# Self-attention over groups of 512 tokens: attention of one group beside the projections of the next, in 32x32 tiles

**Profile.** The page is one execution under the profiler, slowest core; times in us unless marked ns, Lnnn a source line. Parts: engine busy times, 40 slices in busy tenths (PEclk is TensorE's granted clock), DMA queues, the critical chain, the costliest instruction groups (busy, mean ns, idle before and its releaser), DMA issues. The chain is left out here.

```text
span 2518.9 us, 78087 instructions
## 1 busy us (share of the span) xinstructions
PE 2402.2 (95%) x30240; PEld 2157.3 (86%) x30240; DVE 1576.0 (63%) x4482; ACT 1332.3 (53%) x3106; POOL 767.6 (30%) x579
## 2 busy tenths in 40 slices
PE   4989999999999999999999999999978999999998
PEld 3779999999999999999999999999967777777776
DVE  8636666666666666666666666666655456645545
ACT  3336565565565655655656556555545434434342
POOL 5032333423324334233243332332412122211222
PEclk8999999999999999999999999999979999999999
DMA  4431212212112112121121221211221101111001
GB/s 138 150 118 60 80 54 62 74 54 74 61 61 71 58 61 75 56 75 58 61 75 54 68 68 54 80 56 61 71 98 55 42 10 51 50 50 50 0 34 51
DMA packets 80063, 162.42 MB, mean 64 GB/s; under 512 B 9476, under 2 KB 25860, under 8 KB 80004
## 3 DMA queue, kind: packets, MB, share of 16 engines
q1 hardware_dynamic: 80004, 161.59, 19.3%
HBM read 136.39 MB, written 25.17 MB: 64 GB/s over the span
## 5 line engine op out<-in xcount | busy, mean ns | idle before, releaser
L173 POOL TENSOR_TENSOR split_lo<-raw,split_hi 128x512 fp32r<-128x512 f32 x256 | 324.8, 1291 | 1115.2 <-DVE raw L157 1093.3
L962 PE MATMUL b_ps<-split_hi,wk_hi 128*128 128x256 f32 x1024 | 292.7, 286 | 10.3 <-PEq L198 10.3
L962 PE MATMUL b_ps<-wv_hi,split_hi 128*128 128x256 f32 x1024 | 294.4, 287 | 0.0
L962 PE MATMUL b_ps<-wv_lo,split_hi 128*128 128x256 f32 x1024 | 287.7, 281 | 0.0
L962 PE MATMUL b_ps<-wv_hi,split_lo 128*128 128x256 f32 x1024 | 287.5, 281 | 0.0
L962 PE MATMUL b_ps<-split_hi,wk_lo 128*128 128x256 f32 x1024 | 287.1, 280 | 0.0
L962 PE MATMUL b_ps<-split_lo,wk_hi 128*128 128x256 f32 x1024 | 286.7, 280 | 0.0
L677 ACT ACTIVATE b_sm<-b_sm,b_low 128x257 f32<-128x257 f32 x512 | 254.1, 499 | 40.5 <-DVE b_low L751 40.5
L686 ACT ACTIVATE b_sm<-b_sm,b_rinv 128x256 f32<-128x256 f32 x512 | 218.9, 499 | 90.1 <-DVE b_rinv L766 90.1
L173 POOL TENSOR_TENSOR split_lo_rest<-sums,split_hi_rest 128x512 fp32r<-128x512 f32 x192 | 263.0, 1401 | 0.0
L652 ACT COPY b_m<-b_ps 128x512 f32<-128x512 f32 x128 | 75.0, 586 | 314.3 <-PE b_ps L962 314.3
(11 more groups left out here) (205 smaller groups left out, 6445.7 us busy)
## 6 DMA issues: line engine op xcount, KB each, us to landing
raw<-ctx_dram SPq DMA_DIRECT2D x128, 514.0 KB, 4.1
b_mask_raw<-mask_dram SPq DMA_DIRECT2D x256, 64.2 KB, 1.9
raw<-x_scratch SPq DMA_DIRECT2D x16, 1024.0 KB, 6.0
a_x<-x_dram SPq DMA_DIRECT2D x8, 1024.0 KB, 5.2
b_qt<-q_scratch SPq DMA_DIRECT2D x64, 128.0 KB, 2.0
b_x<-x_dram SPq DMA_DIRECT2D x32, 256.0 KB, 4.4
x_scratch<-b_x SPq DMA_DIRECT2D x32, 256.0 KB, 2.0
out_dram<-raw SPq DMA_DIRECT2D x7, 1024.0 KB, 4.5
```

The source lines that it names most:

```text
L173: pool.tensor_tensor(w["x_lo"][par][i], w["x_sum"][i], w["x_hi"][par][i].bitcast(F32), ALU.subtract).then_inc(w["x_lo_done"], 1)
L962: last = pe.matmul(bank(i)[:, a, :], one[:, d, rows], two[:, d, :], start=(n < 4 and (a, d, k) == (0, 0, 0)), stop=((a, d, k) == (1, 1, 2) ...
```

**Old kernel.**

| | before |
|---|---|
| device time, median of 3 | 2521.83 us |
| the profiled execution | 2520.83 us, span 2518.9 us |
| TensorE busy | 2402.2 us (95%) |
| VectorE busy | 1576.0 us (63%) |
| ScalarE busy | 1332.3 us (53%) |
| GpSimd busy | 767.6 us (30%) |
| TensorE busy from 1950 to 2450 us | 468.6 of 500 us |
| VectorE busy from 1950 to 2450 us | 270.5 of 500 us |
| one product block of stage 3 and the four transposes behind it, start to start (2225.72 to 2228.95) | 3.23 us |
| four transposes of 128x128, in the same stretch | 0.60 us |
| one small matmul of the cross-attention stage, mean length: scores (line 989), values (line 1019) | 387 ns, 199 ns |
| exp and mask of one tile in stage 3 (128x512) | 0.60 us, 0.69 us |
| layer norm of 512 tokens on VectorE, 23 instructions by their mean lengths (4 x 0.680 + 4 x 0.157 + 0.908 + 0.170 + 9 x 0.162 + 4 x 0.543) | 8.1 us |

**Computes.**

```python
x = x + _L0_xattn_ref(_layernorm(x), ctx_1024, ctx_1024, mask, ...)   # stages 1 and 2
x = x + _L0_attn_ref(_layernorm(x), Wqkv, Wout)                       # stage 3
x = x + _L0_ffn_ref(_layernorm(x), W, b, logits, u)                   # stage 3

def _L0_attn_ref(x, Wqkv, Wout):        # x: 128 batches, 32 tokens, 512; 16 heads of 32
    q, k, v = split_heads(einsum('btd,ed->bte', x, Wqkv))
    scores = clip(einsum('bhtd,bhsd->bhts', q, k) * SCALE, -10.0, 10.0)
    scores = scores + triu(full((t, t), -1e9), k=1)
    out = einsum('bhts,bhsd->bhtd', softmax(scores, axis=-1), v)
    return einsum('btd,ed->bte', merge_heads(out), Wout)

def _L0_ffn_ref(x, W, b, logits, u):
    idx = argmax(log_softmax(logits) - log(-log(u)))
    return einsum('btd,de->bte', x, W[idx]) + b[idx]
```

**Patch.** Stage 3 is made a pipeline in which `step(s)` does the projections of group s, the attention and the output projection of group s-1 and the FFN of group s-2; there is one step more, and the loop holds two steps. q, k, v and the residual have two buffers. q is kept dense; scores, values and sums are matmuls of 32 rows and 32 columns of weights, with 32 moving columns (128 for the sums). The block-diagonal buffers, their zeroing, the copies `spread` and `o_out` and the multiply on GpSimd are gone; `divide` on VectorE writes the reciprocal and multiplies the values from PSUM by it. Order and waits on all engines are new.

```diff
-        qb = sb("qb", [P, C, TILES * BT, P])
-        k, v = w["v"][:], sb("v", [P, TILES, D])[:]
-        ex = sb("ex", [P, H, S])
-        pr = (sb("pr", [P, H, P]), xn3.rearrange("p t (h q) -> p (t h) q", q=P))
-        rden = sb("rden", [P, 2, SUP])
-        ot = sb("ot", [P, 2, C, P])
+        q = [sb(f"q{k}", [P, C, SUP]) for k in range(2)]
+        k = [sb(f"k{k}", [P, C, SUP]) for k in range(2)]
+        v = [sb("v0", [P, TILES, D]), w["v"]]
+        ex = sb("ex", [P, HG, P])
+        ot = sb("ot", [P, TILES, C, P])
...
-        PROJ, TRN, SC, OT, DEN = (0, 1), (2, 3), (4, 5), (6, 2), (7, 3, 4, 5)
+        PROJ, TRN, AT = (0, 1), (2, 3), 4
+        SCORES, VALUES, SUMS = slice(0, P), slice(2 * P, 3 * P), slice(3 * P, 4 * P)
...
-        def spread(copy, b, t):
-            r = slice(b * S, (b + 1) * S)
-            return copy(pr[t % 2][r, :, r], ex[r])
         def steps(eng, step):
-            step(0, prev=False)
-            step(1)
-            with eng.Fori(2, NSUP - 1) as s:
-                step(s)
-            step(NSUP - 1, more=False)
+            step(0, 0, attend=False, feed=False)
+            step(1, 1, feed=False)
+            with eng.Fori(1, NSUP // 2 - 1) as i:
+                step(i * 2, 0)
+                step(i * 2 + 1, 1)
+            step(NSUP - 2, 0)
+            step(NSUP - 1, 1, more=False)
+            step(NSUP, 0, project=False, more=False)
...
-                for t in range(TILES):
-                    pool.wait_ge(den_done, s * 16 + (4 * t + 4))
-                    pool.wait_ge(o_raw, s * 4 + (t + 1))
-                    o = ot[:, t % 2].rearrange("p c q -> p (c q)")
-                    pool.tensor_tensor(o, o, rden[:, t % 2],
-                                       ALU.mult).then_inc(o_done, 1)
-                    o_low(t)
...
+                def exps(t):
+                    if not attend:
+                        return
+                    act.wait_ge(sc_mm, a * 4 + (t + 1))
+                    wait(act, pv_mm, a * 4 + t)
+                    act.activation(ex[:], ps[:, AT:AT + 4, SCORES], ACT.Exp).then_inc(exp_done, 1)
...
+                exps(0)
+                evac(0)
+                evac(1)
+                evac(2)
+                exps(1)
+                evac(3)
+                if not attend:
+                    self_weight_high(act, w, 3)
+                high3(0)
+                evac(4)
+                high3(1)
+                evac(5)
+                high3(2)
+                exps(2)
+                evac(6)
+                high3(3)
+                evac(7)
+                if not attend:
+                    self_weight_high(act, w, 4)
+                exps(3)
+                evac(8)
+                o_high(0)
+                evac(9)
+                o_high(1)
+                evac(10)
+                o_high(2)
+                evac(11)
                 if more:
-                    for c in range(C - 1):
-                        high(s + 1, c, t2_mm, t2_hi, xt2_hi, qkv_mm, s * 12 + 12)
...
+                def by_batch(columns):
+                    return ps[:, AT:AT + 4, columns].rearrange("p b (g q) -> p b g q", q=S)
+                def divide(t):
+                    if not attend:
+                        return
+                    o = ot[:, t].rearrange("p g (b q) -> p b g q", q=S)
+                    dve.wait_ge(pv_mm, a * 4 + (t + 1))
+                    wait(dve, o_lo, a * 4 - 4 + (t + 1))
+                    for b in range(BT):
+                        i = dve.reciprocal(o[:, b], by_batch(SUMS)[:, b])
+                    i.then_inc(inv_done, 1)
+                    dve.wait_ge(inv_done, a * 4 + (t + 1))
+                    for b in range(BT):
+                        i = dve.tensor_tensor(o[:, b], by_batch(VALUES)[:, b], o[:, b], ALU.mult)
+                    i.then_inc(o_done, 1)
...
+                if project:
+                    ln3()
+                    mask(0)
+                else:
+                    mask(0)
+                    ln3()
+                if not attend:
+                    ln2()
                     self_weight_low(dve, w, 3)
                     self_weight_low(dve, w, 4)
-                if prev:
...
+                def attention_ready(a, n):
+                    if n == 0:
+                        pe.wait_ge(qkv_evac, a * 12 + 12)
+                        wait(pe, o_done, a * 4)
+                    else:
+                        pe.wait_ge(clipped, a * 4 + n)
+                        wait(pe, o_done, a * 4 + (n - 1))
+                def attention(a, p, n):
+                    if n < TILES:
+                        for g in range(C):
+                            for j in range(HG):
+                                r = slice(j * DK, (j + 1) * DK)
+                                for b in range(BT):
+                                    at = slice(n * P + b * S, n * P + (b + 1) * S)
+                                    i = pe.matmul(ps[b * S:(b + 1) * S, AT + j, g * S:(g + 1) * S],
+                                                  k[p][r, g, at], q[p][r, g, at], start=True, stop=True)
+                        i.then_inc(sc_mm, 1)
+                    if n == 0:
+                        return
+                    t = n - 1
                     for g in range(C):
                         for b in range(BT):
-                            i = pe.matmul(ps[b * S:(b + 1) * S, SC[t % 2], g * P:(g + 1) * P],
-                                          k[:, g, t * P + b * S:t * P + (b + 1) * S], qb[:, g, t * BT + b, :],
+                            keys = slice(b * S, (b + 1) * S)
+                            for j in range(HG):
+                                f = g * P + j * DK
+                                pe.matmul(ps[j * DK:(j + 1) * DK, AT + b, 2 * P + g * S:2 * P + (g + 1) * S],
+                                          v[p][keys, t, f:f + DK], ex[keys, j, g * S:(g + 1) * S],
                                           start=True, stop=True)
-                    i.then_inc(sc_mm, 1)
-                if prev:
-                    pe.wait_ge(t3_lo, s * 4)
+                    for b in range(BT):
+                        keys = slice(b * S, (b + 1) * S)
+                        for j in range(HG):
+                            i = pe.matmul(ps[j * DK:(j + 1) * DK, AT + b, SUMS], ones[keys, :], ex[keys, j, :],
+                                          start=True, stop=True)
+                    i.then_inc(pv_mm, 1)
+                def attend_tile(n):
+                    if attend:
+                        attention(a, 1 - par, n)
+                def ready(n):
+                    return (lambda: attention_ready(a, n)) if attend else None
+                def turn3(c):
+                    if feed:
+                        turn_chunk(s - 2, c, xn3, xn3_done, t3_mm, t3_lo)
...
+                project_block(0)
+                project_block(1)
+                project_block(2, ready(1))
+                attend_tile(1)
+                project_block(3)
+                turn3(0)
+                project_block(4)
+                turn3(1)
+                project_block(5, ready(2))
+                turn3(2)
+                attend_tile(2)
+                project_block(6)
+                turn3(3)
+                project_block(7)
+                feed_tile(0)
+                feed_tile(1, ready(3))
+                attend_tile(3)
+                feed_tile(2)
+                feed_tile(3)
+                project_block(8, ready(4))
+                attend_tile(4)
+                project_block(9)
+                project_block(10)
+                project_block(11)
                 for t in range(TILES):
-                    if t == 3:
-                        pe.wait_ge(qkv_evac, s * 12 + 12)
-                        scores(0)
-                    if prev:
-                        tile_product(s - 1, t, xt3_hi, xt3_lo, 4, ffn_mm, y_done, qkv_evac, s * 12 + 12)
-                    if more:
-                        turn_chunk(s + 1, t, xl, xn2_done, t2_mm, t2_lo)
-                def values(n):
-                    t, g = n // 4, n % 4
-                    if g == 0:
-                        pe.wait_ge(pr_act, s * 12 + (3 * t + 3))
-                        pe.wait_ge(pr_dve, s * 4 + (t + 1))
-                        wait(pe, o_raw, s * 4 + (t - 1))
-                        if t == 1 and more:
-                            pe.wait_ge(t2_lo, s * 4 + 8)
-                    for j in range(HG):
-                        r = slice(j * DK, (j + 1) * DK)
-                        m = pr[t % 2][:, g * HG + j, :]
-                        pe.matmul(ps[r, OT[t % 2], g * P:(g + 1) * P],
-                                  v[:, t, g * P + j * DK:g * P + (j + 1) * DK], m, start=True, stop=True)
-                    for j in range(HG):
-                        r = slice(j * DK, (j + 1) * DK)
-                        m = pr[t % 2][:, g * HG + j, :]
```

(241 more changed lines are left out.)

192 lines of the change are left out of this document (57 added, 135 removed).

**Estimate beforehand.** The prediction took TensorE to bound the self-attention stage, with attention waiting for itself. Its terms, -52 + 5 + 14 + 10 = -23 us and 3 us more from the first group, gave 2522 - 26 = 2496 us, between 2472 and 2524.

**Outcome.** Change in run time: +3.5%.

The change makes the kernel slower: 2608.72 us (median of 4 runs, 2606.6 to 2612.93) against 2521.57 us for the kernel before on the same chips, a ratio of 1.0349 (95% interval 1.0331 to 1.0367). That is 87 us more.

The account below looks back on a forecast made before the run.

Parts of the forecast that it names:

- the price of the attention on TensorE: Self-attention stage: 1,152 records a group at 9.5 ns cost 11 us against 10.4 us before, 5 us more over eight groups.
- the forecast's rival: Attention records take 18 ns, set by weight loads; 21 us a group, kernel about 2570 us; slower by over 0.2%: 0.14.
- records at half pace behind ScalarE's copy: After the value products' wait, eight records take 0.44 against 0.24 us; removing this saves 2.5 us a group, 20 us.
- 52 us saved: Self-attention stage: 25.7 us copy wait, most of 8.4 us for low halves and 20 us half pace go, about 52 us.
- the added step without projections: Last pipeline step: no projections to hide VectorE's 34 us of work, so about 10 us is exposed.
- 3 us off for the first group: Start of the self-attention stage: the first group's attention no longer stands alone, saving 3 us more.
- The two waits named as removed: Self-attention stage: value products' wait for ScalarE's copy, 25.7 us, and most of 8.4 us for the low halves, go.
- The predicted stalls of 2 us a step: VectorE's divide holds up the eighth product about 1.3 us, a layer norm the third about 0.5; 14 us in all.

**Why the prediction was wrong.**

The forecast was 2496 us, 26 us faster; the kernel takes 2608.72 us, 87 us slower than the 2521.57 us of before.

**The main cause: bursts of small matmuls use up TensorE's instructions faster than they are fetched.** The change turns 384 attention records (the trace has two for each fp32 matmul) a group into 1,152, each with its own weight load, and runs most of them in bursts of 288. In the changed kernel they run at 8 to 9 ns, an instruction every 4 to 5 ns, while the queue that brings instructions delivers packets of 16 KB (about 256 instructions) some 3.5 us apart when they follow closely. In the middle of every burst of 288, after 111 to 261 records, TensorE stops, mostly for about 2 us, where the program has no wait: 24 stops and 48.2 us at the line of the value products alone, and 69 us in all of waits that no other engine's work ended (the profile calls them issue). Each of the 29 stops in the value products and sums ends 2.3 to 2.9 us after an instruction packet began.

With the same matmuls, cut into pieces of at most 128 records with a product block of 2.8 us between them, the kernel took 2552.53 us, 56 us less; its middle steps took 76.2 us each against 84.3 us, with under 1 us of such stops. That the tile shape is not the reason is shown by the same bursts in tiles of 128 rows: 48.8 us in 24 stops. That the fetch as such is not the reason either is shown by the kernel before with its loop written out, so that instructions are fetched all the time (22 packets against 1 in the same 340 us): 2523.04 us. No run changed the speed of the fetch itself; that the stops are missing instructions rests on these runs and on the packets' times. The Trainium skill, page "Runtime: NRT & Kernel Launch", section "Instruction fetch mechanics", says that the fetch is hidden because an engine issues an instruction only about every 20 cycles; here the trace has records with their loads 8.4 ns apart and 48.2 us of stops, and the measurement decides.

**The step that failed** is the price of the attention on TensorE: 9.5 ns a record, 11 us a group, 5 us more over eight groups, with no term for how the instructions arrive. The pace of a record was about right, 8.4 ns, and the forecast's rival, in which the weight loads slow every record to 18 ns, was wrong. What was missing is that this pace was read from a burst of 64 records in the cross-attention stage (0.76 us), and that it doesn't hold through a burst of 288: on top of the 5 us came 68.8 us of waits called issue, 7.7 us of them behind the loop's jump. The forecast had the number of records, 1,152 against 384, and never asked how the instructions arrive; the loss was not a slower record but a stop between records.

**The half clock was counted as a gain and came back as a cost.** The forecast took 20 us off for records at half pace behind ScalarE's copy, 2.5 us in each of eight groups. That was too much from the start: one group was read, but the kernel before has only 23 us at the lower clock (1.2 instead of 2.4 GHz) in the whole stage, so no more than about 12 us could come back (an estimate: at half pace, half of the time is lost). The waits for that copy did go, but the 23 us became 149 us: behind one stop of 2.2 us, eight products in a row started about 0.43 us apart instead of 0.23 us. By an estimate from the starts of the 208 products at the lower clock, this cost some 37 us, beside the 69 us of stops; before it was 1 us. It came for the most part with the stops: with the bursts in pieces it was 70 us at the lower clock. And it is the smaller loss: with the same bursts in tiles of 128 rows the stops stayed, the lower clock was granted for 63 us only, and the one run took 2598.01 us, 10.7 us less.

With the bursts in pieces, the five middle steps together gained 8 us over before (381.0 against 389.2 us); the forecast's sum, 52 us saved less 5 and 14 over eight groups, would have been some 20 us for five. Part of the difference is the attention itself: in the kernel with the pieces it costs about 14.4 us of TensorE's time a step instead of the 11 forecast. (The starts around the three pieces lie 1.54, 1.01 and 1.43 us apart instead of 0.23, and 0.1 us more goes behind each piece: 3.6 us a tile, four tiles.)

**The last step was mis-sized.** The forecast gave 10 us for the added step without projections, in which VectorE's work has no products to run beside, and took 3 us off for the first group. Filling and emptying the pipeline cost 35.4 us more than before (181.8 against 146.4 us) in the changed kernel, and still 33 us with the bursts in pieces. The last step took 66.3 us, with TensorE busy for 45.51 us at a mean clock of 0.74, for about 36 us of work at the full pace (eight product blocks of 2.8 us, four sets of transposes, 11.5 us of attention); in it TensorE waited 9.3 us for VectorE and 11.4 us for instructions. VectorE's work was seen (34 us forecast, 39.8 us measured), but most of it was taken as running beside TensorE. The two take turns for part of it (exp, mask, values, divide, low halves, tile by tile): with the bursts in pieces and without the last step's sixteen reciprocals that step fell from 69.5 to 61.2 us and the kernel by 4 us, so they are only a part. How the remaining loss of the last step divides between waits and half clock stays open.

**What was right, and what wasn't needed.** The two waits named as removed, 25.7 us for ScalarE's copy and 8.4 us for the low halves on GpSimd, are gone. The predicted stalls of 2 us a step behind VectorE's divide and layer norm hardly exist: in a middle step of the changed kernel (2262.0 to 2347.1 us) all waits listed, 6.1 us, are called issue. The 14 us set down for them were too much, by luck on the side of a longer time.

**A smaller cause** is the loop's jump back: behind it TensorE waited 7.7 us and the step took 95.2 us. The loop body of two steps holds some 5,700 matmul and load instructions and isn't kept (46 packets from 2110 to 2450 us), where the body of before with 1,312 was (1 packet). With the loop written out that step took 84.5 us, but the kernel only 2.3 us less, 2606.39 us. The same page of the Trainium skill states that a taken branch whose target isn't held makes the engine fetch it before it goes on; the trace agrees with its 7.7 us.

**What to carry to other kernels.**

Before work is cut into smaller matmuls, count instructions (matmuls and their loads) in each uninterrupted burst and compare the time that it takes with the time that the instruction queue needs to bring them; here at most some 520 instructions ran before the first stop in a burst, and then mostly 2 us were lost. If the small matmuls must be, put pieces of them between long ones: the same work, cut in three, was worth 56 us. And price the first and the last step of a pipeline as a chain of all engines, not by the busy time of one of them.

**What the runs showed of the hardware.**

- TensorE used records of 32x32 tiles with their weight loads at 8.4 ns each, and stopped in every burst of 288, first after 111 to 261 of them, for 0.6 to 2.6 us (24 stops at the value products, 2.0 us on average). Each of these stops ended 2.3 to 2.9 us after a packet of the instruction queue began, and packets that followed closely were about 3.5 us apart.
- With a loop body of some 1,312 matmul and load instructions the queue brought one packet in 340 us; with one of about 5,700 it brought 46 in the same 340 us, and the jump back cost 7.7 us.
- Fetching instructions all the time (22 packets in 340 us, kernel before written out) left the time at 1.0007 of before.
- With as many stops at the value products (24, 48.8 and 48.2 us), tiles of 128 rows left 63 us at the lower clock and tiles of 32 rows 149 us; the reason wasn't isolated, and between the kernels lay 10.7 us.
